# Graph network, 3125 nodes and 100000 edges: edge arrays loaded as 96+1+1 rows, base registers in sets of four

### Which function is being tuned?

```python
h = jnp.maximum(_layernorm(x), 0.0)
x = x + _L0_gnn_ref(src, dst, h)        # 2 x segment_sum(w * x[dst], src), w from node degrees
h = jnp.maximum(_layernorm(x), 0.0)
x = x + _L1_gnn_ref(h, edge_weight1, ..., src, dst, edge_type_8)   # segment_sum(h2[src, type] * norm, dst)
h = jnp.maximum(_layernorm(x), 0.0)
x = x + _L2_gnn_ref(h, edge_index, ...) # 10 propagations: segment_sum(enorm * h[src], dst)
h = jnp.maximum(_layernorm(x), 0.0)
x = x + _L3_gnn_ref(h, edge_index, edge_attr_16, ...)   # MLP of every edge, mean by dst
```

### What was edited?

Each edge array's 97 full rows are loaded as one transfer of 96 rows and one of a single row, with the 672-edge remainder as before (12 loads instead of 8, and the wait counts to 12). In the build, TensorE and ScalarE hold two sets of four base registers in place of one set of fourteen. The first set is loaded at the head of a turn, every further one after the second block of the four before it: 7 loads of 4 in a turn instead of 2 of 14.

```diff
+RB = (RP - 1) // 16 * 16
-BATCH = 14
+STEP = 4
...
-            for dst, src in ((dst_i, dst_d), (src_i, src_d), (typ_i, et_d)):
-                sp.dma_start(dst[0:RP - 1, :], src[0:(RP - 1) * RE].rearrange("(p c) -> p c", c=RE)).then_inc(s_in, 16)
+            for dst, src in ((dst_i, dst_d), (src_i, src_d), (typ_i, et_d), (nrm_f, ew_d.rearrange("e o -> (e o)"))):
+                sp.dma_start(dst[0:RB, :], src[0:RB * RE].rearrange("(p c) -> p c", c=RE)).then_inc(s_in, 16)
+                sp.dma_start(dst[RB:RP - 1, :], src[RB * RE:(RP - 1) * RE].rearrange("(p c) -> p c", c=RE)).then_inc(s_in, 16)
                 sp.dma_start(dst[RP - 1:RP, 0:RREM], src[(RP - 1) * RE:E].rearrange("(p c) -> p c", c=RREM)).then_inc(s_in, 16)
-            sp.dma_start(nrm_f[0:RP - 1, :], ew_d[0:(RP - 1) * RE, :].rearrange("(p c) o -> p (c o)", c=RE)).then_inc(s_in, 16)
-            sp.dma_start(nrm_f[RP - 1:RP, 0:RREM], ew_d[(RP - 1) * RE:E, :].rearrange("(p c) o -> p (c o)", c=RREM)).then_inc(s_in, 16)
...
-            pe_base = [pe.alloc_register(f"pe_base{k}") for k in range(BATCH)]
+            pe_base = [[pe.alloc_register(f"pe_base{j}_{k}") for k in range(STEP)] for j in range(2)]
...
-                            elif k % BATCH == 0:
-                                pe.load(pe_base, base_row[0:1, bass.ds(i * UNR + k, BATCH)])
-                            b = pe.snap(pe_base[k % BATCH], min_val=0, max_val=LASTBASE)
+                            elif k == 0:
+                                pe.load(pe_base[0], base_row[0:1, bass.ds(i * UNR, STEP)])
+                            b = pe.snap(pe_base[k // STEP % 2][k % STEP], min_val=0, max_val=LASTBASE)
...
+                        if k % STEP == 1 and k + STEP < UNR:
+                            pe.load(pe_base[(k // STEP + 1) % 2], base_row[0:1, bass.ds(i * UNR + (k - 1 + STEP), STEP)])
...
-            act_base = [act.alloc_register(f"act_base{k}") for k in range(BATCH)]
+            act_base = [[act.alloc_register(f"act_base{j}_{k}") for k in range(STEP)] for j in range(2)]
...
-                        if k % BATCH == 0:
-                            act.load(act_base, base_row[0:1, bass.ds(i * UNR + k, BATCH)])
-                        b = act.snap(act_base[k % BATCH], min_val=0, max_val=LASTBASE)
+                        if k == 0:
+                            act.load(act_base[0], base_row[0:1, bass.ds(i * UNR, STEP)])
+                        b = act.snap(act_base[k // STEP % 2][k % STEP], min_val=0, max_val=LASTBASE)
...
+                        if k % STEP == 1 and k + STEP < UNR:
+                            act.load(act_base[(k // STEP + 1) % 2], base_row[0:1, bass.ds(i * UNR + (k - 1 + STEP), STEP)])
...
-            dve.wait_ge(s_in, 16 * 8)
+            dve.wait_ge(s_in, 16 * 12)
```

### What did one profiled run look like?

How to read it: one execution, slowest core, us unless ns; L and a number is a source line. 1 busy time by engine, 2 the same in 40 slices (tenths; PEclk the granted TensorE clock), 3 DMA queues, 4 the chain that set the end, 5 groups by cost and what they waited for, 6 DMA issues and landing times.

```text
span 3286.7 us, 70211 instructions
## 1 busy us (share of the span) xinstructions
PE 2115.2 (64%) x19708; PEld 1418.3 (43%) x19709; DVE 1937.9 (59%) x6961; ACT 882.0 (27%) x1954; POOL 1538.4 (47%) x1618
## 2 busy tenths in 40 slices
PE   0788888887541111111111899997988888888887
PEld 0333333876541111111110899995444444444443
DVE  2787888644655545555455766666555555555555
ACT  0566666402310000000000000002444444444443
POOL 3000000002777777777776000002777777777775
PEclk9999999887655555555555999996999999999999
DMA  0000000002111111111111000001323322222222
GB/s 27 1 0 0 0 0 0 3 3 66 20 21 19 19 19 20 20 20 19 19 19 17 2 2 2 2 2 35 54 52 52 53 52 53 52 51 53 52 51 39
DMA packets 201882, 81.66 MB, mean 25 GB/s; under 512 B 147752, under 2 KB 201368, under 8 KB 201760
## 3 DMA queue, kind: packets, MB, share of 16 engines
q0 software_dynamic: 50176, 38.64, 7.4%
q1 hardware_dynamic: 151584, 41.21, 6.0%
HBM read 73.17 MB, written 6.53 MB: 24 GB/s over the span
## 4 chain that ended last, share of the span: by engine, by line
PE 37%; POOL 27%; issue 22%; DMA 5%; DVE 5%; ACT 2%; SPq 1%; POOLq 0%; DVEq 0%; ACTq 0%
POOL scr L484 16%; PE psum L588 12%; POOL adj L496 12%; PE psum L536 7%; PE psum L544 5%; DMA scr<-msg_table,scr 2%; PE psum L583 2%; DMA adj<-node_table,adj 2%; PE psum L712 1%; PE psum L706 1%; PE psum L722 1%; PE psum L728 1%; ACT adj L803 1%; PE psum L715 1%; SPq L363 1%
## 5 line engine op out<-in xcount | busy, mean ns | idle before, releaser
L484 POOL DMA_INDIRECT scr<-msg_table,scr x784 | 756.6, 965 | 946.7 <-issue 936.6
L496 POOL DMA_INDIRECT adj<-node_table,adj x784 | 749.5, 956 | 715.6 <-issue 691.4
L636 PE MATMUL psum<-scr 128*128 128x48 bf16 x2352 | 128.3, 214 | 790.5 <-DVEq L1133 790.5
L636 PEld LDWEIGHTS psum<-scr 128*128 128x128 bf16 x2352 | 102.8, 116 | 818.8 <-DVEq L1133 818.7
L588 PE MATMUL psum<-scr,adj 128*128 128x144 bf16 x6600 | 414.5, 226 | 0.0
L588 PEld LDWEIGHTS psum<-scr,adj 128*128 128x128 f16 x6600 | 412.9, 98 | 0.0
L795 ACT ACTIVATE adj<-psum 128x312 f32 (+1 forms) x784 | 320.2, 432 | 168.4 <-PE psum L544 163.5
L536 PE MATMUL psum<-scr 128*128 128x312 f16 (+1 forms) x1568 | 342.0, 301 | 11.8 <-DVE scr L1000 7.1
L998 DVE TENSOR_SCALAR scr<-iota_code,scr 128x600 f16<-128x600 f16 x784 | 259.4, 373 | 93.5 <-PE psum L536 85.4
L544 PE MATMUL psum<-adj,identh 128*128 x784 | 246.7, 315 | 66.0 <-issue 64.2
L829 ACT COPY scr<-idx_msg 128x4 uint32 (+1 forms) x196 | 37.6, 194 | 910.7 <-PE psum L636 908.7
(11 more groups left out here) (216 smaller groups left out, 3093.1 us busy)
## 6 DMA issues: line engine op xcount, KB each, us to landing
adj<-rel_rows SPq DMA_DIRECT2D x196, 128.0 KB
scr<-msg_table,scr POOLq DMA_INDIRECT x784, 2.4
adj<-node_table,adj POOLq DMA_INDIRECT x784
adj<-in_edge_attr_dram SPq DMA_DIRECT2D x390, 16.0 KB
msg_table<-scr SPq DMA_DIRECT2D x25, 192.0 KB, 1.8
node_table<-adj SPq DMA_DIRECT2D x1, 600.0 KB, 4.9
x<-in_x_dram SPq DMA_DIRECT2D x1, 576.0 KB
out_dram<-x SPq DMA_DIRECT2D x2, 288.0 KB
```

The lines of the kernel that those rows point to most:

```text
L484: pool.indirect_dma_start(out=GM[:, k, t * D:(t + 1) * D], out_offset=None, in_=msg_table, in_offset=bass.IndirectOffsetOnAxis(ap=IDX[:, k ...
L496: pool.indirect_dma_start(out=G3[:, k, t, 0:D], out_offset=None, in_=node_table, in_offset=bass.IndirectOffsetOnAxis(ap=IDX3[:, k, t:t + 1 ...
L636: last = nc.tensor.matmul(psum[:, 4 + k % 2, 0:D], lhsT=OH1[:, k % 2, t, :], rhs=GP[:, k % 2, t, j, :], start=(t == 0 and j == 0), stop=(t ...
```

### How fast was the old version?

| | before |
|---|---|
| median of 3 runs | 3285.35 us (3279.17 to 3289.41) |
| profiled execution, span | 3286.7 us |
| 0 to 97 us: DVE busy, ACT busy, POOL busy | 25.66, 12.26, 32.29 us |
| 97 to 566 us (build, 469 us): PE, DVE, ACT busy | 398.35, 376.33, 311.39 us |
| whole span: PE, DVE, ACT, POOL busy | 2115.2, 1937.9, 882.0, 1538.4 us |

### What happened to the run time?

The edit saved 2.5% of the run time.

The changed kernel takes 3201.76 us (3197.11 to 3203.86), the kernel before 3286.28 us in the same comparison (3279.17 to 3289.41): ratio 0.9746, interval 0.9731 to 0.9761, 84.5 us less. The profiled execution spans 3202.0 us (before: 3286.7).

The account below looks back on a forecast made before the run. VectorE was taken to bound the kernel, first waiting for the edge arrays until 66.78 us, then pacing the build. 3285 - 51 (start) - 26 (build) = 3208 us, between 3180 and 3242.

Parts of the forecast that it names:

- 51 us from the start: Wait for the edge arrays: VectorE starts near 13 us instead of 66.8, 54 us less, 3 us given back.
- 26 from the build: Count matrix build: 25 us from middle stalls and 14 from heads saved, 13 us given back to short loads.
- A load of 97 rows ran through one DMA engine: Edge array loads: each 388 KB load bound to one of 16 engines, about 14 us; spread, four take at most 8.
- GpSimd's memset, which now runs beside VectorE's first operations, costs 3 us: Kernel start: the long memset, until now finished before VectorE begins, overlaps its first operations and gives back 3 us.
- In the build time is lost only where registers are loaded: Build: VectorE loses 1.79 us at one load and 3.73 us at the other, in each of 14 turns.
- VectorE is the pacer: Build of the count matrix: VectorE sets the pace, losing time only at register loads.
- The stall of 1.8 us at the middle of a turn: Build, middle load of each 28-block turn: the stall should go, saving 14 x 1.8 = 25 us.
- the one of 3.7 us at its head: Build, head of each turn: the 3.73 us stall should shrink by about 1 us, saving 14 us.
- Six short loads a turn cost 0.15 us each: Build, TensorE and ScalarE: short loads delay VectorE by 0.15 us each, giving back 84 x 0.15 = 13 us.
- Four registers cost clearly less than fourteen: Build's register loads: inferred from a VectorE loop turn with a load of four costing 0.79 us elsewhere.
- The strongest way to the other side: 96 rows still use one engine, loads cost 0.8 us whatever their length: 67 us against 25, 3327 us; slower's chance 0.02.

### Why was the prediction right, and which of its terms were not?

The predicted time, 3208 us (3180 to 3242), is 6 us from the measured 3201.8. That closeness is luck: the two terms behind it were both off by more than that, in opposite directions. 51 us from the start and 26 from the build were forecast, 39.5 and about 42 came.

The measured 84.5 us has two causes of equal weight. The edge arrays alone, loaded as 96+1+1 rows, give 3241.2 us: a load that one DMA engine had carried at 26 GB/s is spread, and the build begins 39.5 us earlier. The registers alone, in fours, give 3241.5 us: no register load starts 8 bytes off a multiple of 16 any more, and the build is 42 us shorter. Each is 41 us faster than the kernel before.

- **A load of 97 rows ran through one DMA engine: right.** Before, the four 388 KB loads ran one after the other at 26 GB/s, until 66.8 us, with a DMA share of 0.06, which is one engine of sixteen; after, with 96+1+1 rows, nearly all was loaded by 12.5 us, at up to 265 GB/s and a share of 0.96, and VectorE's first conversion started at 10.9 us (13 forecast). The Trainium skill, "DMA: Bandwidth & Descriptors", in "Why a DMA increments its semaphore by 16 and not by 1", says that a copy goes to the largest number of engines up to 16 that divides the slowest dimension (the slowest whose size is not 1) of both its sides. By that rule 97, a prime, gets one and 96 gets sixteen; both traces agree, with the shares above.

- **GpSimd's memset, which now runs beside VectorE's first operations, costs 3 us: the term that was mis-sized at the start, it cost 16.4.** VectorE's first operation, a conversion of 98x1024 numbers, took 17.06 us instead of 0.69 and ended at 27.9 us, just behind a 24 us memset that GpSimd had begun at 3.3. With half of the memset given to ScalarE the memset ended at 15.4 us, the conversion at 16.0, and the kernel took 3189.2 us instead of 3201.8. Where only the edge arrays were changed the conversion began 1.7 us later and ended at the same moment, 27.9 us. So of the 56 us by which the data came earlier, 39.5 reached the build. The prediction saw the overlap but took it for a slowdown by a share; the conversion came to its end only when the memset was done. The Trainium skill, "SBUF — State Buffer", in "Who interferes with whom", says this: VectorE in its two-port modes, which a cast can enter, and GpSimd share one pair of ports; whoever issues first has it for the whole instruction, and the other is fully blocked. The trace agrees: the memset had begun at 3.3 us and the conversion at 10.9, and the conversion was held. VectorE's own memset of 3072 elements, begun at 3.1 us, was over after 2.62 us, 21.6 us before the long one.

- **In the build time is lost only where registers are loaded: right. VectorE is the pacer: not borne out.** VectorE's idle time ahead of its one-hots fell from 93.5 to 49.1 us, 44 us, which is the build's gain of 42 us (477.8 to 435.7). That shows where the time went, but not who sets the pace: VectorE's busy time stayed the same (384.9 and 386.1 us), so its idle time had to fall with the build. VectorE can make a block in 0.90 us, as at the start of the build, but its blocks come every 0.99 us between two register loads, and the gaps at the loads end with a matmul of TensorE. The chain that ended last in the build is 83% TensorE's matmuls, 3% ScalarE and 14% unexplained waiting, with nothing of VectorE. TensorE's identity matmul needs the write-back of the block before in the same half, and the rows have one 0.99 us after the other (249.09 and 250.08 us, ScalarE's write-backs beginning at 249.52 and 250.50). That this loop of TensorE and ScalarE is the pacer is argued from these rows; no run varied it. The forecast did not suffer by it, since VectorE's gaps show TensorE's stalls.

- **The stall of 1.8 us at the middle of a turn goes, the one of 3.7 us at its head shrinks by 1 us: both came, but each with the other's size, and this is the step that failed in the build.** The gap of 3.73 us was the middle's and that of 1.79 us the head's: the loads themselves are in the trace (1.33 us at the head, 3.35 us in the middle, fourteen registers both), and the prediction had not looked at them. So it took 1.8 us for the stall that vanishes, and it was 3.7 us, plus 0.5 us behind it while the clock was at its lower level (granted 0.50 for 2.5 us, after TensorE had stood still for 3.3 us). At the head 1.0 us went (1.79 to 0.76). By these rows the two ends of a turn gave 14 x (3.73 + 0.51) = 59 and 14 x 1.03 = 14 us, where 25 and 14 were forecast.

- **Six short loads a turn cost 0.15 us each: they cost 0.37.** Behind each of them ScalarE's gap is 0.56 us instead of 0.21 and ends with TensorE's matmul, and VectorE waits 0.37 us; a load of four takes TensorE's queue 0.33 us. That is 84 x 0.37 = 31 us where 13 were forecast. (All of VectorE's waits for TensorE in the changed build are 40.5 us in 98 gaps; less 14 x 0.76 at the heads, that leaves 0.36 us for each of the 84.) By rows of the two traces a turn gains 3.73 + 0.51 + 1.79 - 0.76 - 6 x 0.37 = 3.05 us, times 14 is 43 us. So the stalls gave 34 us more than forecast and the short loads took 18 more; of the 16 us that this leaves, the start's shortfall of 11.5 us took back most.

- **"Four registers cost clearly less than fourteen": true of the number, but not the main cause.** The support for it, a gap of 0.79 us at a loop turn of VectorE elsewhere, holds a load of four of 0.34 us and more besides, so it is no price of the load. The main cause of the build's gain is where the loads start. Counted in bytes from the start of the row of bases, turn i's head load began at 112 i, a multiple of 16, and its middle load 56 further, 8 beyond a multiple of 16; in the changed kernel every load begins at a multiple of 16. Before, the loads took TensorE's queue 14 x 1.33 + 14 x 3.35 = 65.5 us, after 98 x 0.33 = 32.5 us; had the fourteen in the middle only been as fast as those at the head, it would have been 37.2 us (an estimate from these durations), so that shortness adds 5 of the 33 us. With the changed kernel's row of bases moved by 8 bytes, each load of four took 1.00 us instead of 0.33 and the kernel 3269.4 us, 68 us more. With two long loads, of 16 and 12 registers, both starting at a multiple of 16 bytes, no load took over 1.13 us, the build was 7 us shorter than with seven short loads, and the kernel took 3188.6 us. That every load starts at a multiple of 16 bytes is what the change brought; cutting them short was only its means. Nor did loading a set ahead of its use add anything: with one set of four, loaded in the old place, the kernel took 3201.9 us.

- **The strongest way to the other side (one engine still, and loads of 0.8 us each, whatever their length) did not come.** Loads of four that take that long exist, though: with the 8-byte shift they took 1.00 us, and the register part then cost the build 25 us (502.4 against 477.8) instead of gaining 42. The kernel (3269.4 us) stayed ahead of the one before (3282.2 us beside it) only by the early start.

### What carries over to other kernels?

Look at the leading dimension of every load on the path: here one row too many left it on one DMA engine of sixteen, and splitting that row off cost four more issues of about 0.27 us. When a transfer is made earlier, look at what the engines are doing at the new moment: here a memset that had cost nothing held VectorE for 16 us. When a kernel reads registers from SBUF, look up the load instructions' own durations before guessing at the gaps around them, and try starts at multiples of 16 bytes before making the loads shorter. An engine's idle time that falls by as much as the stage does not make it the pacer; look at the chain that ended last, and at how fast the engine goes when nothing holds it.

### What was not expected of the hardware?

- Registers loaded from SBUF on TensorE's queue: 4, 12 and 16 registers from a multiple of 16 bytes took 0.33, 0.84 to 0.86 and 1.11 to 1.13 us; 4 and 14 registers from 8 bytes beyond one took 1.00 and 3.35 us, 240 to 250 ns each; 14 from a multiple of 16 took 1.33 us. That fits whole 16-byte groups read at once and single registers at 0.24 us: 0.844 for twelve and 2 x 0.24 for the other two is 1.32 us. The groups are inferred from these durations; other offsets than 0 and 8 were not tried. The offsets are counted from the first byte of the row of bases; at which address the row itself begins is in no trace. ScalarE's loads show the same (0.31 and 0.91 us for four, 1.22 and 3.05 us for fourteen).
- A VectorE conversion of 98x1024 from int32 to f32 waited up to 16 us for a GpSimd memset that reads nothing, while a VectorE memset went through beside it in 2.62 us.
